# One transformer layer with tile routing: the last batch in a drain of its own, another split of the final stores, and a changed order in the first batches

### What does this kernel compute?

```python
h = tok_ref(x)                       # embed, conv, two softmax blocks, concat: (16, 512, 512)
h = h + attn_ref(layernorm(h))       # 16 heads of 32
x = layernorm(h)                     # _forward of the last part; normalized once more inside
xf = (x - mean(x)) * rsqrt(var(x) + eps) * gamma + beta
cluster = argmax(sign(xf) @ cluster_sigs.T)
tile_idx = argmax(where(in_cluster, sign(xf) @ tile_sigs.T, -inf))   # one of 64 tiles per token
x_slice = xf[8 columns of tile_idx]
mn, mx = min and max of x_slice over ALL tokens of the same tile     # needs every batch
u = clip((x_slice - mn) / (mx - mn + 1e-8), 0, 1 - 1e-6)
gi = int(u * 16)
delta = (bases[tile_idx, j, gi] + slopes[tile_idx, j, gi] * x_local) * oscale[tile_idx]
out = h + x + (delta at the 8 columns of tile_idx)
```

### What was edited?

In the last pass of the slot loop's place stands a `drain` on each engine. VectorE takes GpSimd's affine and sign product there, in an order of its own, and the one-hots of batches 0 to 14 are made between the output tiles. The selection is prepared in lots of 2, 6 and 8 batches instead of four times 4. `DENSE` has 28 tiles instead of 24, so 36 tiles are left for the indirect add. In the first batches the split of the V weights and the second embedding come at other places, and the first K rows are copied from ScalarE's queue.

```diff
-DENSE = [(n, r) for n in range(B) for r in ((3,) if n % 2 == 0 else (2, 3))]
+DENSE = [(n, r) for n in range(B) for r in ((3,) if n in (0, 2, 6, 10) else (2, 3))]
-ONEHOTS = 4
-ONEHOT_SLOT = {6: range(0, 12), 8: range(12, B - 1)}
+ONEHOT_AT = [range(0, 4), range(4, 8), range(8, 12), range(12, B - 1)]
-WEIGHT_SLOT = [8, 11, 13]
+WEIGHT_SLOT = [8, 11]
+VALUE_SLOT = 3
-AHEAD = 4
+CHUNKS = [range(0, 2), range(2, 8), range(8, B)]
+ROWS_BEHIND = {0: range(2, 5), 1: range(5, 8), 2: range(8, 10), 3: range(10, 12), 4: range(12, 14), 5: range(14, B)}
-    for b in range(-2, B + 1):
+    for b in range(-2, B):
...
 # SyncE, to_stack: the first K's rows come from ScalarE's queue
+                if k != 1:
+                    sp.wait_ge(qk_hi_ready, k + 1)
...
 # ScalarE, unit
+                    if name == "K0" and n == 0:
+                        act.wait_ge(qk_hi_ready, 2)
+                        for i in range(HG):
+                            nc.scalar.dma_start(k_stack[0:DH, 0, i, :].bitcast(F32), qk_part[0][DH * i:DH * (i + 1), 1, :].bitcast(F32)).then_inc(first_hi, 16)
...
 # TensorE
+            def drain(n):
+                for j in range(R):
+                    for part in range(KT):
+                        unit(B, f"OUT{j}", n, part)
+                pe.wait_ge(prob_ready, HG * SLOTS * B)
+                for turned in range(B - 1):
+                    onehots_turned(turned)
...
-            for n in range(AHEAD):
+            for n in CHUNKS[0]:
                 last = rows_of(n)
...
-                if n + AHEAD < B:
-                    last = rows_of(n + AHEAD)
-                    if n % AHEAD == AHEAD - 1:
+                for later in ROWS_BEHIND.get(n, ()):
+                    last = rows_of(later)
+                    if later + 1 in (CHUNKS[2][0], B):
                         last.then_inc(fin_tok, 1)
...
 # ScalarE
+            def drain(n):
+                for r in range(R):
+                    for kept in ONEHOT_AT[r]:
+                        onehots_kept(kept)
+                    if r == R - 1:
+                        act.wait_ge(tail_in, 16 * TAIL_LOADS)
+                        a(table_part(0), table[:, 0:2 * DS * GRID], ACT.Copy).then_inc(table_hi, 1)
+                    act.wait_ge(xf_ready, R * n + r + 1)
+                    wait(act, route_vec, ROUTE_STEPS * (R * n + r - 2) + 1)
+                    a(sign[:, r % 2, :], xf[:, r % 2, :], ACT.Sign).then_inc(sign_ready, 1)
...
 # VectorE
-                weight_rest(2)
...
+                            if b == -1 and step[1] == "ZT3":
+                                embed(b + 2)
+                            if b == -1 and step[1] == "EX":
+                                weight_rest(2)
...
+            def drain(n):
+                attn_norm(n, G - 1)
+                for j in range(R):
+                    unit(B, f"OUT{j}", n)
+                    for m in ONEHOT_AT[j]:
+                        make_onehots(m)
+                def xf_rows(r):
+                    k, x = R * n + r + 1, xf[:, r % 2, :]
+                    dve.wait_ge(ln2_pool, LN2_STEPS * (2 * n + r // 2 + 1))
+                    wait(dve, route_vec, ROUTE_STEPS * (R * n + r - 2) + CHOOSE_STEPS + 1)
+                    vec.tensor_scalar(x, back_h[:, r, :], coef[:, r, 2:3], coef[:, r, 3:4], ALU.mult, ALU.add).then_inc(xn_ready, 1)
+                    dve.wait_ge(xn_ready, k)
+                    vec.tensor_tensor(x, x, gamma[:, :], ALU.mult).then_inc(xg_ready, 1)
+                    dve.wait_ge(xg_ready, k)
+                    vec.tensor_tensor(x, x, beta[:, :], ALU.add).then_inc(xf_ready, 1)
+                def base_rows(r): ...    # base of the output, stored by SyncE
+                def choose(r): ...       # sign product, then route(n, r)
+                def take(r): ...         # pick(n, r)
+                xf_rows(0)
+                xf_rows(1)
+                choose(0)
+                base_rows(0)
+                base_rows(1)
+                take(0)
+                choose(1)
+                xf_rows(2)
+                take(1)
+                xf_rows(3)
+                choose(2)
+                base_rows(2)
+                base_rows(3)
+                dve.wait_ge(table_hi, 1)
+                vec.tensor_tensor(table_part(1), table[:, 0:2 * DS * GRID], table_part(0).bitcast(F32), ALU.subtract).then_inc(table_lo, 1)
+                take(2)
+                choose(3)
+                take(3)
...
 # GpSimd
+            def drain(n):
+                for pair in range(2):
+                    ln2(n, pair)
+                for r in range(R):
+                    mask_xf(n, r)
```

More of the change, by code:

```diff
@@ L291, in onehots, with rows_bank @@
         def onehots(n):
-            buf, half = (recip, sel_t)[n % ONEHOTS // 2], n % 2
-            return buf[:, half * R * NT:(half + 1) * R * NT].rearrange("p (r t) -> p r t", t=NT)
+            buf = recip[:, :] if n == B - 1 else prob[:, n // 8, n // 2 % HG, :]
+            return buf[:, n % 2 * R * NT:(n % 2 + 1) * R * NT].rearrange("p (r t) -> p r t", t=NT)
+        def rows_bank(chunk):
+            return (ps_m[:, 2, :], ps_v)[chunk % 2]
         def onehot_bank(n):
-            return ps_u[0:NT, n % 2, :]
+            return ps_u[0:NT, 0, :] if n == B - 1 else ps_t[0:NT, n % 2, :]
         def dense_base(k):
@@ L304, in dense_onehot @@
         def dense_onehot(k):
-            return (xf[:, 1, :], h_emb[:, 2:2 + T], bout[:, :])[k // DS][:, k % DS * NT:(k % DS + 1) * NT]
+            return (xf[:, 1, :], h_emb[:, 2:2 + T], bout[:, :], xf[:, 0, :])[k // DS][:, k % DS * NT:(k % DS + 1) * NT]
         def table_part(p):
@@ L376, in build @@
         stack_hi = sem("stack_hi")
+        first_hi = sem("first_hi")
         q_stack_in = sem("q_stack_in")
@@ L546, in to_stack @@
                 again, low = (DH, 2 * DH) if which else (2 * DH, DH)
-                sp.wait_ge(qk_hi_ready, k + 1)
-                for i in range(HG):
-                    sp.dma_start(stack[0:DH, g, i, :], hi[DH * i:DH * (i + 1), :]).then_inc(stack_hi, 16)
+                if k != 1:
+                    sp.wait_ge(qk_hi_ready, k + 1)
+                    for i in range(HG):
+                        sp.dma_start(stack[0:DH, g, i, :], hi[DH * i:DH * (i + 1), :]).then_inc(stack_hi, 16)
                 sp.wait_ge(qk_lo_ready, k + 1)
@@ L552, in to_stack @@
                     sp.dma_start(stack[low:low + DH, g, i, :], lo[DH * i:DH * (i + 1), :]).then_inc(stack_in, 16)
-                sp.wait_ge(stack_hi, 64 * (k + 1))
+                if k == 1:
+                    sp.wait_ge(first_hi, 64)
+                else:
+                    sp.wait_ge(stack_hi, 64 * (k + (k == 0)))
                 sp.dma_start(stack[again:again + DH, g, :, :], stack[0:DH, g, :, :]).then_inc(stack_in, 16)
@@ L625, in batch @@
                             sp.dma_start(back_h[:, r, :], out_rows[b, r]).then_inc(back_in, 16)
+            def drain(n):
+                for r in range(R):
+                    sp.wait_ge(base_ready, n * R + r + 1)
+                    sp.dma_start(out_rows[n, r], back_h[:, r, :]).then_inc(base_out, 16)
             run_batches(batch)
             sp.wait_ge(attn_mm, SLOTS * B)
+            sp.wait_ge(fin_pe, B - 1)
             for dst, src in tail_loads:
                 sp.dma_start(dst, src).then_inc(tail_in, 16)
+            drain(B - 1)
             sp.wait_ge(out_mm, R * B)
@@ L770, in batch @@
                                 last.then_inc(attn_mm, 1)
[L771 to L775, removed]
             def onehots_turned(n):
                 pe.wait_ge(fin_vec, 1 + n)
-                if n >= 2:
+                if 2 <= n < B - 1:
                     pe.wait_ge(fin_act, n - 1)
@@ L803, in _ @@
             nc.tensor.transpose(ps_m[0:NT, 1, 0:P], tile_min[:, :], ident[:, :]).then_inc(fin_pe, 1)
+            pe.wait_ge(h2_ready, R * B)
             onehots_turned(B - 1)
@@ L813, in rows_of @@
                     k = 3 * (n * R + r)
-                    bank = (ps_m[:, 2, :], ps_v)[n // AHEAD % 2]
+                    bank = rows_bank([n in chunk for chunk in CHUNKS].index(True))
                     last = mm(bank[:, k:k + 3], onehot_t(n, r), table[:, 256:259], start=True, stop=True)
                 return last
-            for n in range(AHEAD):
+            for n in CHUNKS[0]:
                 last = rows_of(n)
@@ L943, in batch @@
                         weight_parts(WEIGHT_SLOT.index(t))
+                    if preparing(b, t, VALUE_SLOT):
+                        weight_parts(2)
                     exps = SEL_EXP_TILES[t] if present(b + 2) else {}
@@ L971, in batch @@
                             unit(b, step[1], b + step[2])
-                    if b == B and t in ONEHOT_SLOT:
-                        for n in ONEHOT_SLOT[t]:
-                            onehots_kept(n)
                     if late is not None and t == SLOTS - 1:
@@ L982, in onehots_kept @@
                 a(onehot_t4(n), onehot_bank(n), ACT.Copy).then_inc(fin_act, 1)
```

(40 more changed lines are left out.)

### Where does the old version spend its time?

The page is one execution under the profiler, slowest core; times in us unless marked ns, Lnnn a source line. Parts: engine busy times, 40 slices in busy tenths (PEclk is TensorE's granted clock), DMA queues, the critical chain, the costliest instruction groups (busy, mean ns, idle before and its releaser), DMA issues. The chain is left out here.

```text
span 2016.7 us, 29367 instructions
## 1 busy us (share of the span) xinstructions
PE 1802.8 (89%) x8044; PEld 1114.2 (55%) x8044; DVE 1579.4 (78%) x3451; ACT 1602.4 (79%) x4085; POOL 726.8 (36%) x1164
## 2 busy tenths in 40 slices
PE   3899999999999999999999999999999999976381
PEld 2656555555555565655555655656555655532271
DVE  5465797978888887979797878888796977775696
ACT  3589898989888898989898988888897988872254
POOL 2010434333343434243433324342424323334367
PEclk7989999999999999999999999999999999987655
DMA  4425252524344342525252434435251524321243
GB/s 153 113 64 132 52 136 64 135 77 123 98 106 111 90 128 73 148 51 140 57 135 77 121 94 105 118 79 139 59 137 56 135 65 109 82 53 47 96 95 77
DMA packets 125940, 198.12 MB, mean 98 GB/s; under 512 B 40464, under 2 KB 44496, under 8 KB 121680
## 3 DMA queue, kind: packets, MB, share of 16 engines
q1 hardware_dynamic: 117968, 191.87, 36.0%
q0 software_dynamic: 7808, 4.36, 1.6%
HBM read 53.86 MB, written 40.53 MB: 47 GB/s over the span
## 5 line engine op out<-in xcount | busy, mean ns | idle before, releaser
L1228 DVE TENSOR_REDUCE minus_max<-ps_m 128x1 f32<-128x512 f32 x1024 | 684.1, 683 | 201.3 <-PE ps_m L737 198.9
L924 ACT ACTIVATE ps_m<-ps_m,minus_max 128x512 f32<-128x512 f32 x1024 | 684.6, 670 | 64.5 <-DVE minus_max L1228 62.2
L963 ACT ACTIVATE prob<-ps_t 128x512 f32<-128x512 f32 x1024 | 583.4, 598 | 126.2 <-PE ps_t L753 121.2
L737 PE MATMUL ps_m<-k_stack,q_stack 96*128 96x512 f32 x1024 | 441.8, 455 | 23.1 <-ACT ps_m L924 20.0
L753 PE MATMUL ps_t<-q_stack,k_stack 98*128 98x512 f32 x1024 | 436.9, 462 | 25.1 <-DMA q_stack<-shift_t 17.3
L753 PEld LDWEIGHTS ps_t<-q_stack,k_stack 98*128 98x128 f32 x1024 | 191.8, 191 | 176.7 <-issue 71.8
L737 PEld LDWEIGHTS ps_m<-k_stack,q_stack 96*128 96x128 f32 x1024 | 190.7, 190 | 172.3 <-ACT ps_m L924 80.7
L768 PE MATMUL ps_v<-prob,v 128*32 128x512 f32 x2048 | 262.8, 616 | 0.6 <-ACT prob L963 0.6
L714 PE MATMUL ps_u<-wo,attn_t 128*128 128x512 f32 x512 | 254.5, 597 | 2.7 <-DVE attn_t L1132 2.7
L924 ACT ACTIVATION_READ_ACCUMULATOR ps_m<-ps_m,minus_max 128x1 f32 x1024 | 217.8, 213 | 0.0
L1449 POOL TENSOR_TENSOR sign<-sign,slope_sign 128x512 bf16<-128x512 bf16 x64 | 74.5, 1164 | 366.2 <-ACT sign L934 365.7
(11 more groups left out here) (195 smaller groups left out, 3146.7 us busy)
## 6 DMA issues: line engine op xcount, KB each, us to landing
out_h<-back_h SPq DMA_DIRECT2D x88, 256.0 KB, 2.5
q_stack<-qk_hi SPq DMA_DIRECT2D x256, 64.0 KB, 2.0
q_stack<-qk_lo SPq DMA_DIRECT2D x256, 64.0 KB, 2.0
q_stack<-q_stack SPq DMA_DIRECT2D x64, 256.0 KB, 3.0
k_stack<-qk_hi SPq DMA_DIRECT2D x256, 64.0 KB, 2.0
k_stack<-qk_lo SPq DMA_DIRECT2D x256, 64.0 KB, 2.0
k_stack<-k_stack SPq DMA_DIRECT2D x64, 256.0 KB, 3.1
recip<-recip_rows SPq DMA_DIRECT2D x256, 64.0 KB, 2.2
```

Source lines behind the costliest of these rows:

```text
L737: mm(bank, q_stack[0:SCORE_ROWS, sg, i, qt * P:(qt + 1) * P], k_stack[0:SCORE_ROWS, sg, i, :], start=True, stop=True).then_inc(max_mm, 1)
L924: a(bank, bank, ACT.Exp, bias=minus_max[:, g % 2, s:s + 1], accum_out=exp_sum[:, g % 2, s:s + 1]).then_inc(exp_sum_ready, 1)
L963: a(prob[:, t % 2, i, :], ps_t[:, i % 2, :], ACT.Exp).then_inc(prob_ready, 1)
L1228: vec.tensor_reduce(minus_max[:, mg % 2, k:k + 1], stream_bank(step), X_AXIS, ALU.max, negate=True).then_inc(max_ready, 1)
```

### How fast was the old version?

| quantity | us |
|---|---|
| median of 3 executions | 2016.08 (2015.61 to 2019.05) |
| profiled execution: own time | 2018.53 |
| profiled execution: span | 2016.7 |
| busy: TensorE / VectorE / ScalarE / GpSimd | 1802.8 / 1579.4 / 1602.4 / 726.8 |
| TensorE busy in 0 to 20, 20 to 40, 40 to 60 us | 6.14, 5.28, 16.90 |
| VectorE busy in 1880 to 1900, 1900 to 1920, 1920 to 1940 us | 16.20, 10.64, 19.52 |
| GpSimd busy in 1980 to 2017 us | 27.16 |

### Faster or slower?

The kernel now needs 0.98% less time.

| | before | after |
|---|---|---|
| median of the executions, us | 2015.84 | 1995.16 |
| range, us | 2010.89 to 2019.05 | 1994.09 to 1996.00 |
| span of the profiled execution, us | 2016.7 | 1993.2 |

The ratio is 0.9902, 95% interval 0.9886 to 0.9919: 20.7 us less, where 28 were forecast. The medians are of four executions each.

The account below looks back on a forecast made before the run. One serial tail was taken to bound the kernel, with VectorE the limit from routing's start. Scatters starting 17 us earlier, plus 8.9 for four fewer, minus 1, plus 3 at the start, gave 28 us: 1988 us, between 1978 and 2001.

Parts of the forecast that it names:

- one serial tail: Last batch to kernel end: VectorE's routing, TensorE's rows of four batches (6.9 us), then GpSimd's 40 scatters, 2.22 us each.
- the block of one-hots: VectorE, last batch: other batches' one-hots stand between the first tile's norm at 1853.9 and its scoring at 1873.3.
- The affine: VectorE's last-batch routing: the affine adds two passes of about 0.69 us to a norm of 0.55.
- The routing's length: Last batch on VectorE: routing starts near 1855.5, takes 35.5 us, ends near 1891, 15.5 us earlier.
- The small first lot: TensorE before the scatters: two batches instead of four save 3.5 us; six batches' rows behind give back about 2.
- four scatters fewer save 8.9 us: GpSimd's scatters at the end: 2.22 us each, so four fewer of the 40 save 8.9 us.
- The first batches: Kernel start: V weights leave the path ahead of the first scores, K's copies get their own queue; 3 us saved.
- the near tie: End of kernel: VectorE's last delta comes about 1980, nearly tying with GpSimd, and takes 1 us back.

### Why the forecast of 28 us was right in direction and a third too large

**The main cause.** The change took 20.7 us off (23.5 between the profiled executions), and the largest part, 12.6 us, is that the last batch's first tile no longer waits before it is scored: 24.1 us after the last attention's end instead of 37.9, 13.8 less, of which the later tiles gave 1.2 back. Two things held it, and each was put back alone. With gamma, beta and the signs back on GpSimd, the first scores came 8.3 us later and the kernel took 2002.7 us instead of 1995.2; with the one-hots of the other batches back in a block ahead of the scores, they came 6.4 us later and it took 2000.8. With both, the stretch from attention's end to the last minimum was 68.5 us, of 71.1 before and 58.5 after: the two overlap, and 10.0 of the 12.6 us are shown to be theirs; the other 2.6 are open.

**What bounds the tail.** The forecast said one serial tail, VectorE for the routing and then GpSimd for the scatters, with TensorE's rows of the first batches between. For the routing that held. Behind it, it held in the kernel before, but in the kernel after GpSimd is no longer what the end waits for until late: the chain that ended last runs over TensorE's rows and table products until 1927.8 us, over VectorE until 1945.5, and on GpSimd only then. The forecast also blamed the block of one-hots for the 19.4 us between first norm and first scores; that was incomplete. GpSimd computed the coefficients of tiles 2 and 3 before tile 0's affine, ScalarE stood behind that affine with the one-hots it should have kept, and so VectorE's block stood still for 8.45 us. The affine stood in the forecast as a cost to VectorE alone, not as a gain of 8.3 us for the first tile. The change removed both causes, so the sum was hardly hurt by it; that is luck and not foresight.

**The routing's length.** Forecast: 35.5 us from the first norm on, beginning near 1855.5, an end 15.5 us earlier. Measured: 38.7 us (1847.98 to 1886.64), and measured from the attention's end 12.6 us less. The duration came out 3.2 us longer: one norm pass took 1.40 us beside GpSimd's mask instead of 0.55, the four bases 2.85 us instead of 2.2, and two masks were waited for (1.52 and 1.25 us) and not one. GpSimd was late for the first of them, because it was still at the coefficients of tiles 2 and 3 until 1856.3 us:

```profile
1849.37 0.65 POOL L1480 TENSOR_TENSOR scr<-scr 128x2 f32<-128x2 f32 x1
...
1856.41 1.07 POOL L1541 TENSOR_TENSOR xf<-xf,onehot 128x512 f32<-128x512 f32 x1
```

They took 9.1 us beside VectorE's new affine passes and 6.8 us in the kernel with the affine back on GpSimd, where the pass that answers to the first one shown took 0.19. Undisturbed, VectorE's passes cost what they cost in the kernel before; what was missed is that they and GpSimd's stretch beside each other, and the second wait for a mask.

**The small first lot.** Forecast: 3.5 us won, 2 given back. TensorE's part did fall from 6.9 to 3.5 us, yet the first scatter came only 1.0 us sooner, because the first delta is finished behind the start on batch 1's table, for which VectorE waited 2.85 us: on TensorE three batches of rows stood ahead of it. Then GpSimd starved for 3.24 and 3.65 us. With lots of four put back, the way to the first scatter grew by 1.0 and the scatters shrank by 2.1 us: the uneven lots cost 1.1 us net. The forecast counted a gain of 1.5.

**The step that failed: four scatters fewer save 8.9 us.** It took the mean price of a scatter, 2.22 us, for what one fewer is worth. With 24 plain tiles instead of 28, the scatters took 90.5 us instead of 86.3: four are worth 4.2 us. Half of what is missing went into the scatters that stay: waits for deltas left out, they take 2.21 us each with 36 and 2.14 with 40. The other half is that GpSimd, with fewer scatters at hand, waited 2.1 us more for deltas. With lots of four, where no scatter but the first waited for a delta, 36 took 84.2 us, 2.34 each, and the 40 of the kernel before 88.9 us, 2.22 each: four are worth 4.7 us. This makes up most of the gap: the stretch of the scatters fell by 2.6 us and not by the 7.9 that were summed for it. What slows the others down, the plain transfers in the DMA queues or something else, was not separated.

**The first batches.** Forecast: 3 us, from the V weights leaving the path ahead of the first scores and a queue of its own for K's copies. The first normalized tile came 3.9 us sooner, because neither ScalarE's pass over the V weights (1.9 us) nor VectorE's (2.3 us) stood ahead of it any more; with that part undone it went back to 39.1 us. At batch 0's first attn_t pass it was 122.1 us against 126.0 before, and 124.2 with the part undone. At the end single executions hide it: over seven profiled ones of kernels that share the program's body, the last attention ended between 1826.6 and 1831.7 us, and the earliest was the one without this part. Averages show more. Estimated from the spans of all executions, the last attention ended at 1832.6 us in the kernel before (22 executions) and at 1827.7 in the kernels with the new first batches (28): 4.8 us earlier. Undone, it was 1831.1 (four, from 1826.6 to 1836.3), which points to the first batches and is too few to prove it. What the queue for K's copies gave was not tried by itself. So the 3 us were about the right size, not too large, and the 7.2 us between the two profiled executions are in part chance.

**The sum.** Forecast: 15.5 for the routing, 1.5 for the lots, 7.9 for the scatters with the near tie, 3 for the start. Measured: 12.6, 1.0 for the way to the first scatter, 2.6, and about 4.8 by the estimate. The 1.8 us more at the start cover part of the 8.7 missing in the tail.

**VectorE near a tie with GpSimd.** The last delta was forecast near 1980 and came at 1978.4; the last plain sum ended at 1987.6 and the last scatter at 1990.9. That step held, for the last deltas.

The Trainium skill bears on the stretched pass: SBUF — State Buffer, section "Who interferes with whom", says that a VectorE `tensor_scalar` in its two-port mode and a GpSimd instruction exclude one another for a whole instruction. The trace agrees that they disturb one another: 0.54 us alone, 1.40 us beside a GpSimd pass of 1.07 us. The same section of the Trainium skill has the one that issues first go through; here VectorE's pass began first, by 0.04 us on the record, and was yet the one stretched, so these starts do not bear that out. Neither the mode nor the lock is seen in a trace, and no experiment separated them.

### What carries over to other kernels?

Where an engine's wait names its neighbour, follow that neighbour's own wait: here VectorE waited for TensorE, TensorE for ScalarE, ScalarE for GpSimd, and GpSimd did work for tiles 2 and 3 first. In the last pass of a pipeline nothing is left to fill the gaps, so an order that is right in the steady state is worth writing anew for the critical tile. Price work moved from a saturated engine at the difference that a run without it shows, not at the mean of one instruction; here that was 1.05 us and not 2.22.

### What did the runs show of the hardware?

A VectorE pass of one scalar pair over 128x512 fp32 takes 0.54 to 0.55 us, and 1.40 when a GpSimd pass over a whole tile runs at the same time (1.59 in the kernel before, beside a GpSimd pass of 1.26); in the kernel after, the same line shows both:

```profile
1863.62 1.40 DVE L1322 TENSOR_SCALAR xf<-back_h,coef 128x512 f32<-128x512 f32 x1
...
1869.26 0.55 DVE L1322 TENSOR_SCALAR xf<-back_h,coef 128x512 f32<-128x512 f32 x1
```

The two-tensor pass over the same tile took 0.69 us on VectorE and 1.26 on GpSimd, whose passes over 128x2 took 0.65 us beside VectorE's two-tensor passes and 0.20 in most other places. In three stretches of the tail of the kernel after (start:end, length, busy time of each engine, granted clock, DMA share, GB/s) TensorE has only the lower of its two clocks, 0.50 or 1.2 GHz, although it is busy throughout the first two:

```profile
1887.00:1904.00 17.00, 17.00 (x80) 16.34 (x79) 9.59 (x30) 0.77 (x2) 0.00 (x0) 0.50 0.17 64
1904.00:1927.00 23.00, 23.00 (x109) 23.00 (x110) 20.05 (x49) 12.31 (x50) 16.38 (x11) 0.50 0.40 71
1927.00:1991.00 64.00, 19.11 (x76) 16.46 (x75) 54.01 (x117) 44.13 (x176) 45.97 (x26) 0.50 0.57 142
```

From 1850 to 1880 us it was busy for 7.0 us only, at a granted clock of 0.63, and the stretch from 1907 to 1925 us of the kernel before, just as full, also has 0.50. In the kernel after, this work is on the chain that ended last until 1927.8 us. What these rows of batches and tables would take at full clock was not tried.
